# A language-model tower on one core: the causal mask moved from TensorE to GpSimd, and the last network written out without a loop

### What is the reference?

```python
# causal attention: x of [2, 2048, 128]
logits = jnp.einsum('bhqd,bhkd->bhqk', q, k) * scale
causal = jnp.triu(jnp.ones((t, t), dtype=bool), 1)
logits = jnp.where(causal, -jnp.inf, logits)
attn = jax.nn.softmax(logits, axis=-1)
out = jnp.einsum('bhqk,bhkd->bhqd', attn, v)
...
# last network: 4096 tokens, 8 experts of 128 -> 512 -> 128
leaf_probs = _leaf_probs(flat_x, rw, rb)              # [n, 8]
h = jnp.einsum('nd,edh->neh', flat_x, w1) + b1[None]
h = jax.nn.gelu(h, approximate=False)
y = jnp.einsum('neh,ehd->ned', h, w2) + b2[None]
out = jnp.einsum('ned,ne->nd', y, leaf_probs)
```

### What was edited?

The keys-first mask matmul is removed. ScalarE's exp now runs on the unmasked scores, and GpSimd then sets the part of the probability tile above the diagonal to zero in place, with an affine select on a 128x128 block of 32-bit numbers; the product with the values waits for GpSimd on diagonal tiles and for ScalarE on others. The last network is written out without a loop: the transposes of a chunk come five blocks into the next one, the residual add three blocks into it, and the ring of hidden tiles has six places instead of four. Only the eight sets of probabilities that are read are loaded.

```diff
-HB = 4
+HB = 6
+NH = NC * HK
+ADD1 = LAG1 + 1
+TURN1 = LAG1 + 2
...
# SyncE, the last network
+            def load_weights(c):
+                if c >= 2:
+                    sp.wait_ge(weighed, (c - 1) * HK)
+                sp.dma_start(pbc[:, c % 2], leaf_rows.ap()[:, c * CH:(c + 1) * CH].partition_broadcast(P)).then_inc(pbc_loaded[c % 2], 16)
...
-            with sp.Fori(0, NC // 2) as i:
-                for s in range(2):
-                    sp.wait_ge(yout_ready, i * 2 + (s + 2))
-                    sp.dma_start(a["out"]..., yout[:, s]).then_inc(yout_stored[s], 16)
-                    if s == 0:
-                        sp.wait_ge(weighed, (i * 2 + 1) * HK)
-                        sp.dma_start(pbc[:, 0], leaf_rows2(i * 2 + 2)).then_inc(pbc_loaded[0], 16)
-                    else:
-                        sp.wait_ge(weighed, (i * 2 + 2) * HK)
-                        sp.dma_start(pbc[:, 1], leaf_rows2(i * 2 + 3)).then_inc(pbc_loaded[1], 16)
-            for s in range(2):
-                sp.wait_ge(yout_stored[s], 16 * (NC // 2 + 1))
-                sp.wait_ge(pbc_loaded[s], 16 * (NC // 2 + 1))
+            for c in range(NC):
+                if c + 2 < NC:
+                    load_weights(c + 2)
+                sp.wait_ge(yout_ready, c + 1)
+                sp.dma_start(a["out"]...[c], yout[:, c % 2]).then_inc(yout_stored[c % 2], 16)
+            for s in range(2):
+                sp.wait_ge(yout_stored[s], 16 * (NC // 2))
...
# VectorE
+            for n in range(NH + ADD1):
+                c, k = divmod(n, HK)
+                if n < NH:
+                    if k == 0:
+                        dve.wait_ge(pbc_loaded[c % 2], 16 * (c // 2 + 1))
+                    dve.wait_ge(gelu_done, n + 1)
+                    h = hid[:, n % HB, :]
+                    nc.vector.tensor_tensor(h, h, pbc[:, c % 2, k // KF, :], ALU.mult).then_inc(weighed, 1)
+                if c > 0 and k == ADD1 - 1:
+                    y = c - 1
+                    dve.wait_ge(used, HK * c)
+                    if y > 0:
+                        dve.wait_ge(yT_mm, y)
+                    nc.vector.tensor_tensor(yT, bank[3 + y % 2], hT[:, y * CH:(y + 1) * CH], ALU.add).then_inc(yT_ready, 1)
...
# GpSimd, the attention
+            for u in range(UN):
+                for i in range(CB):
+                    for k in range(TC * i, TC * (i + 1)):
+                        j, q0 = exp_tiles(i)[k]
+                        n = tiles_before(u, i) + k
+                        pool.wait_ge(exp_done, n + 1)
+                        diag = PT[n % WR][:, q0:q0 + P]
+                        nc.gpsimd.affine_select(diag, diag, [[1, P]], ALU.is_ge, 0.0, base=0, channel_multiplier=-1).then_inc(masked, 1)
...
# TensorE, the attention
-                diag = j >= TC * i
                 last = nc.tensor.matmul(out[:, q0:CH], KS[0:KROWS, u % RING, j * P:(j + 1) * P],
                                         QS[0:KROWS, u % RING, i * CH + q0:(i + 1) * CH], start=True, stop=True)
-                if diag:
-                    last = nc.tensor.matmul(out[:, q0:q0 + P], identb, mask_kq, start=False, stop=True, skip_group_check=True)
                 last.then_inc(st_ready, 1)
...
-                    pe.wait_ge(exp_done, n + 1)
+                    if j >= TC * i:
+                        pe.wait_ge(masked, (u * CB + i) * TC + j - TC * i + 1)
+                    else:
+                        pe.wait_ge(exp_done, n + 1)
...
# TensorE, the last network
+            for n in range(NH + TURN1 + 1):
+                c, k = divmod(n, HK)
+                if n < NH:
+                    if n >= 4:
+                        pe.wait_ge(gelu_done, n - 3)
+                    nc.tensor.matmul(hidden_bank(n), f1[:, k // KF, (k % KF) * P:(k % KF + 1) * P], xnT[:, c * CH:(c + 1) * CH],
+                                     start=True, stop=True).then_inc(hid_mm, 1)
+                if LAG1 <= n < NH + LAG1:
+                    y, q = divmod(n - LAG1, HK)
+                    if q == 0:
+                        if y >= 2:
+                            pe.wait_ge(yT_ready, y - 1)
+                        nc.tensor.matmul(bank[3 + y % 2], fb2, leafT[:, y * CH:(y + 1) * CH], start=True, stop=False)
+                    pe.wait_ge(weighed, n - LAG1 + 1)
+                    nc.tensor.matmul(bank[3 + y % 2], f2[:, q // KF, q % KF, :], hid[:, (n - LAG1) % HB, :],
+                                     start=False, stop=(q == HK - 1)).then_inc(used, 1)
+                if c > 0 and k == TURN1:
+                    y = c - 1
+                    pe.wait_ge(yT_ready, y + 1)
+                    if y > 0:
+                        pe.wait_ge(yout_ready, y)
+                    for t in range(TC):
+                        last = nc.tensor.transpose(bank[5][:, t * P:(t + 1) * P], yT[:, t * P:(t + 1) * P], ident[:, :])
+                    last.then_inc(yT_mm, 1)
```

More of the change, by code:

```diff
@@ L235, in tower @@
         mask_qk = arena_b[:, 3584:3648].bitcast(BF16)
-        mask_kq = arena_b[:, 3648:3712].bitcast(BF16)
-        masks = arena_c[:, 5632:5888].rearrange("p (k c) -> p k c", k=2)
+        masks = arena_c[:, 5632:5760]
         identb = arena_b[:, 3712:3776].bitcast(BF16)
@@ L268, in tower @@
         leaf3 = arena_b[:, 5632:5632 + NT * 8].rearrange("p (t i) -> p t i", i=8)
-        leaf_rows = nc.dram_tensor("leaf_rows", [E, N + 2 * CH], F32, kind="Internal")
+        leaf_rows = nc.dram_tensor("leaf_rows", [E, N], F32, kind="Internal")
         loaded, tok_loaded, loaded0, zeroed = sem("loaded"), [sem(f"tok_loaded{b}") for b in range(B)], sem("loaded0"), sem("zeroed")
@@ L306, in tower @@
         st_ready, exp_done, pv_done, ot_copied, otT_ready, otT_read = sem("st_ready"), sem("exp_done"), sem("pv_done"), sem("ot_copied"), sem("otT_ready"), sem("otT_read")
-        o_done, oT_ready = sem("o_done"), sem("oT_ready")
+        o_done, oT_ready, masked = sem("o_done"), sem("oT_ready"), sem("masked")
         loaded5, node_mm, node_ready, node_sig = sem("loaded5"), sem("node_mm"), sem("node_ready"), sem("node_sig")
@@ L343, in hidden_bank @@
             return bank[(0, 1, 2, 6)[m % 4]]
-        def leaf_rows2(c):
-            return leaf_rows.ap()[:, bass.ds(c * CH, CH)].partition_broadcast(P)
         blk = ctx.enter_context(nc.Block())
@@ L451, in _ @@
             sp.wait_ge(leaf_stored, 16)
-            def load_weights(c, s):
-                sp.dma_start(pbc[:, s], leaf_rows.ap()[:, bass.ds(c * CH, CH)].partition_broadcast(P)).then_inc(pbc_loaded[s], 16)
-            load_weights(0, 0)
+            def load_weights(c):
+                if c >= 2:
+                    sp.wait_ge(weighed, (c - 1) * HK)
+                sp.dma_start(pbc[:, c % 2], leaf_rows.ap()[:, c * CH:(c + 1) * CH].partition_broadcast(P)).then_inc(pbc_loaded[c % 2], 16)
+            load_weights(0)
             sp.wait_ge(leafT_copied, NC)
             sp.dma_start(leaf_rows.ap()[:, CH:N], leafT[:, CH:N]).then_inc(leaf_stored, 16)
-            sp.dma_start(leaf_rows.ap()[:, N:N + 2 * CH], leafT[:, 0:2 * CH]).then_inc(leaf_stored, 16)
-            sp.wait_ge(leaf_stored, 48)
-            load_weights(1, 1)
-            with sp.Fori(0, NC // 2) as i:
-                for s in range(2):
-                    sp.wait_ge(yout_ready, i * 2 + (s + 2))
-                    sp.dma_start(a["out"].rearrange("(c t p) d -> c p t d", t=TC, p=P)[bass.ds(i * 2 + s, 1)].rearrange("c p t d -> (c p) t d"),
-                                 yout[:, s]).then_inc(yout_stored[s], 16)
-                    if s == 0:
-                        sp.wait_ge(weighed, (i * 2 + 1) * HK)
-                        sp.dma_start(pbc[:, 0], leaf_rows2(i * 2 + 2)).then_inc(pbc_loaded[0], 16)
-                    else:
-                        sp.wait_ge(weighed, (i * 2 + 2) * HK)
-                        sp.dma_start(pbc[:, 1], leaf_rows2(i * 2 + 3)).then_inc(pbc_loaded[1], 16)
+            sp.wait_ge(leaf_stored, 32)
+            load_weights(1)
+            for c in range(NC):
+                if c + 2 < NC:
+                    load_weights(c + 2)
+                sp.wait_ge(yout_ready, c + 1)
+                sp.dma_start(a["out"].rearrange("(c t p) d -> c p t d", t=TC, p=P)[c], yout[:, c % 2]).then_inc(yout_stored[c % 2], 16)
             for s in range(2):
-                sp.wait_ge(yout_stored[s], 16 * (NC // 2 + 1))
-                sp.wait_ge(pbc_loaded[s], 16 * (NC // 2 + 1))
+                sp.wait_ge(yout_stored[s], 16 * (NC // 2))
         def centre_bank(n, c):
@@ L877, in _ @@
             then(nc.vector.tensor_scalar(bqk[:, 0:1], bqk[:, 0:1], 0.25, None, ALU.mult))
-            for dst, src in ((mask_qk, masks[:, 0, :]), (mask_kq, masks[:, 1, :]), (identb, ident[:, :])):
+            for dst, src in ((mask_qk, masks), (identb, ident[:, :])):
                 nc.vector.tensor_copy(dst, src)
@@ L973, in _ @@
                 nc.vector.tensor_copy(leafT[:, c * CH:(c + 1) * CH], bank[1 + c % 2][0:E, :]).then_inc(leafT_copied, 1)
```

(21 more changed lines are left out.)

### Where does the old version spend its time?

One profiled execution on the slowest core, in us unless ns is written; L12 is line 12 of the kernel. 1 busy time (PEld: TensorE's weight loads), 2 busy tenths in 40 slices (PEclk: granted clock), 3 DMA queues, 4 the chain that ended last, 5 costly groups with the idle time before them and its releaser, 6 DMA issues.

```text
span 1827.9 us, 29294 instructions
## 1 busy us (share of the span) xinstructions
PE 1673.5 (92%) x9516; PEld 908.7 (50%) x9517; DVE 952.6 (52%) x2017; ACT 829.0 (45%) x1729; POOL 161.6 (9%) x153
## 2 busy tenths in 40 slices
PE   6797879999699976799999999999889999999997
PEld 4655745664389864424444444443454444444443
DVE  6524476615144443697787887873233433334332
ACT  4243233334255542416666666667523443434432
POOL 0000000001740616600000000000000000000000
PEclk9899999999899996859999999999989999999999
DMA  6000000040132311320000101002030011201111
GB/s 217 2 1 1 7 1 1 1 199 29 63 90 63 99 52 48 135 80 29 23 32 20 35 19 36 19 2 93 2 96 26 27 52 52 52 4 47 52 52 52
DMA packets 69333, 87.21 MB, mean 48 GB/s; under 512 B 9557, under 2 KB 51802, under 8 KB 68074
## 3 DMA queue, kind: packets, MB, share of 16 engines
q1 hardware_dynamic: 65138, 77.51, 13.4%
q0 software_dynamic: 4096, 8.40, 1.6%
HBM read 62.45 MB, written 23.23 MB: 47 GB/s over the span
## 4 chain that ended last, share of the span: by engine, by line
PE 81%; DVE 6%; POOL 4%; issue 3%; ACT 3%; DMA 2%; SPq 0%; DVEq 0%; ACTq 0%; POOLq 0%
PE high L1515 10%; PE low L1592 9%; PE low L1480 6%; PE low L1600 6%; PE high L1600 6%; PE low L1413 4%; PE high L1422 4%; PE high L1497 4%; PE high L1592 3%; DVE arena_c L939 2%; PE high L1328 2%; PE low L1497 2%; PE high L1523 2%; POOL arena_c L1173 2%; POOL xbuf L1166 2%
## 5 line engine op out<-in xcount | busy, mean ns | idle before, releaser
L939 DVE TENSOR_REDUCE arena_c<-low 128x1 f32<-128x512 f32 (+3 forms) x640 | 351.0, 601 | 92.5 <-PE low L1480 69.7
L981 DVE TENSOR_TENSOR arena_b<-arena_b,arena_a 128x512 f32<-128x512 f32 x256 | 176.9, 692 | 264.0 <-ACT arena_b L1148 258.6
L1131 ACT ACTIVATE arena_c<-high 128x512 f32<-128x512 f32 (+3 forms) x426 | 212.7, 539 | 79.7 <-PE high L1497 42.1
L1480 PE MATMUL low<-arena_a 96*128 96x512 bf16 (+3 forms) x640 | 235.7, 376 | 8.6 <-DMA arena_a<-qk_parts 6.2
L1148 ACT ACTIVATE arena_b<-low,arena_b 128x512 f32<-128x512 f32 x192 | 132.0, 687 | 185.2 <-PE low L1592 185.2
L1592 PE MATMUL low<-xnT,arena_a 128*128 x384 | 196.0, 595 | 1.4 <-DVE arena_c L973 1.4
L1515 PE MATMUL high<-arena_c,arena_b 128*32 128x512 f32 (+3 forms) x1280 | 189.7, 540 | 1.2
L1131 ACT ACTIVATE arena_c<-low 128x512 f32<-128x512 f32 x214 | 115.5, 540 | 87.7 <-PE low L1500 64.7
L1497 PE MATMUL high<-arena_a 99*128 99x512 bf16 (+3 forms) x426 | 146.6, 350 | 4.5 <-ACT arena_c L1131 4.5
L1093 ACT ACTIVATE arena_b<-low,arena_b 128x128 f32<-128x128 f32 x320 | 91.5, 368 | 111.6 <-PE low L1413 111.6
L1480 PEld LDWEIGHTS low<-arena_a 96*128 96x128 bf16 x640 | 63.4, 99 | 154.5 <-DVE arena_c L939 104.4
(11 more groups left out here) (270 smaller groups left out, 2294.6 us busy)
## 6 DMA issues: line engine op xcount, KB each, us to landing
arena_a<-leaf_rows SPq DMA_DIRECT2D x10, 2048.0 KB, 9.5
arena_a<-in_w SPq DMA_DIRECT2D x4, 2048.0 KB, 18.8
qk_parts<-arena_b SPq DMA_DIRECT2D x16, 384.0 KB, 3.4
arena_a<-qk_parts SPq DMA_DIRECT2D x32, 192.0 KB
xbuf<-arena_b SPq DMA_DIRECT2D x2, 2560.0 KB, 21.7
arena_b<-xbuf SPq DMA_DIRECT2D x80, 64.0 KB
ybuf<-arena_b SPq DMA_DIRECT2D x80, 64.0 KB
arena_a<-qk_parts SPq DMA_DIRECT2D x32, 128.0 KB
```

The lines of the kernel that those rows point to most:

```text
L939: nc.vector.tensor_reduce(pm[:, v % 2, qt, s:s + 1], bank[n % SB][:, 0:w], X, ALU.max).then_inc(s1_read, 1)
L981: nc.vector.tensor_tensor(h, h, pbc[:, s, k // KF, :], ALU.mult).then_inc(weighed, 1)
L1131: nc.scalar.activation(PT[n % WR][:, q0:CH], bank[SB + n % SB][:, q0:CH], ACT.Exp).then_inc(exp_done, 1)
L1480: last = nc.tensor.matmul(out[:, 0:w], QS[0:KS_ROWS, u % RING, qt * P:(qt + 1) * P], KS[0:KS_ROWS, u % RING, CH * s:CH * s + w], start=Tru ...
```

### How long did it take before?

| what | us |
|---|---|
| median of three runs | 1835.67 |
| profiled execution, its own time | 1829.72 |
| its span | 1827.9 |
| busy in the span: PE, DVE, ACT, POOL | 1673.5, 952.6, 829.0, 161.6 |
| stretch 1150 to 1200 (attention), busy of 50: PE, DVE, ACT, POOL | 49.82, 39.87, 32.29, 0.00 |
| stretch 1500 to 1550 (last network), busy of 50: PE, DVE, ACT, POOL | 49.00, 20.05, 19.14, 0.00 |
| granted TensorE clock in both stretches, of full speed | 1.00 |
| first and last start of the keys-first mask matmul (L1500), 256 of them | 810.6, 1302.0 |
| from issue to landing, last store of the output (256 KB) | 2.5 |
| from issue to landing, last load of the probabilities (2048 KB) | 9.8 |

### Faster or slower?

The edit saved 1.2% of the run time.

The changed kernel took 1812.7 us, the median of four runs (1810.8 to 1814.42); the kernel before, timed beside it, 1834.74 us (1833.13 to 1836.81). The ratio is 0.9879, with a 95% interval of 0.9862 to 0.9896: faster by 22 us, and between 19 and 25 us by the interval. The prediction was 1809 us in a range of 1801 to 1821.

What follows compares the result with a forecast made beforehand. TensorE was taken to bound both changed stages (busy 49.82 of 50 us in the attention, 49.00 of 50 in the last network). Gains of 12 + 7 + 8 = 27 us take 1835.7 to 1809 us, range 1801 to 1821.

Steps and rivals of the forecast that it cites:

- the attention: Attention stage: 256 removed mask matmuls, each holding TensorE 0.06 us, make 15 us, of which 12 us were counted as gain.
- the chunk ends: Last network: VectorE's residual add, 0.99 us of TensorE idle, goes under the next chunk's matmuls at seven boundaries: 7 us.
- the end of the kernel: Span's end: without the unread probability load issued at 1817.63, the end comes at about 1819.9 instead of 1827.9: 8 us.
- The start of the network: Start of the last network: waits for the first probabilities as before; no gain or loss counted.
- rounds of four long maxima: Attention: rounds where VectorE sets the pace once TensorE is quicker, so 12 us of the 15 come back.
- GpSimd's select: Attention, diagonal tiles: a select of 128 columns takes 0.3 to 0.5 us; up to about 1 us each should cost nothing.
- The way to the other side: Attention: selects of 2.1 us, 538 us against the stage's 491, make TensorE wait: 1868 us; slower by over 0.2%: chance 0.04.

### Why was the prediction right in direction and range, and where it missed?

The prediction was 27 us of gain, as 12 from the attention, 7 from the chunk ends and 8 from the end of the kernel; measured were 22 us (1834.74 to 1812.7 us, ratio 0.9879, interval 0.9862 to 0.9896). The two profiles show 18.4 us of it in the changed stages.

**The main cause of the gain is the last network**, with 10.1 of these 18.4 us; 7.8 come from the attention. The network's 10.1 are 9.1 at the chunk ends and 8.5 at the end, less 7.5 that its start lost.

**The end**: the kernel before issued a 2 MB load of probabilities that nobody reads behind its last store, and its span ended when that landed, 13.3 us behind the last matmul of the network; in the changed kernel it is 4.8 us. Taking only the useless loads from the kernel before gave 7.2 us (interval 3.7 to 10.5), and 8.2 us in that stretch. The prediction said 8, for this reason. That step was right.

**The chunk ends**: the step was that VectorE's residual add, for which TensorE waited 0.99 us at each chunk's end, goes under the next chunk, seven times, for 7 us. The network from its first product to its last matmul became 6.9 us shorter. That agreement is in part luck. At full clock, which it had with the row distance of the table put back, it became 9.1 us shorter (457.98 to 448.87 us), 1.3 at each boundary; 2.2 us of this went again to a slow clock at the start. The term was too small because the profile's 0.99 us of idle time begin at the modelled end of a matmul, 0.59 us after its start, while in a steady run the next one starts 0.43 us after it. In the kernel before, from the last second matmul to the transpose:

```profile
1408.51 0.59 PE L1600 MATMUL low<-arena_b,arena_a 128*128 128x512 f32 x1
1410.10 0.66 PE L1606 MATMUL high<-ident,arena_b 128*128 128x128 f32 x4 [0.99 <-DVE arena_b L984]
```

These are 1.59 us, so the wait costs 1.16 of the 1.3. After the change TensorE has no idle time left at the seven boundaries. The reason is read from the traces: no run moved the add alone, and the loop went and the ring of hidden tiles grew together with it.

**The start of the network is the step that failed.** The prediction said that the start of the stage "waits for the first probabilities as before", and so put it at nothing. It does wait for them, but they come 5.3 us later: the load takes 14.7 us instead of 9.5. The change had also cut the table in HBM from 5120 columns to 4096, for the columns were there only for the useless loads, and so the distance between two of its eight rows fell from 20,480 to 16,384 bytes. TensorE then stood for 7.0 us, and came back at 1.2 GHz, half its other level of 2.4, which cost 2.2 us more (pairs of matmuls of 1.87 and 1.70 us, where the stage has 0.86). With only the old row distance put back in the changed kernel the load took 9.1 us, TensorE's wait 0.8 us, the clock did not fall, these two stretches were 7.8 us shorter, and the kernel took 1804.6 us (ratio 0.9867, 0.9833 to 0.99; the interval overlaps that of the changed kernel, so it is the trace that shows it). No run changed the size of the table without its row distance. The Trainium skill, "DMA: Bandwidth & Descriptors", section "Latency and other measured facts", tells of copies that slow down at row distances of large powers of two, measured from 512 KiB on, and, at 4 MiB, of full rate again with 4 KiB of padding. Here rows of 16 KiB against rows of 20 KiB did it, in a read that is broadcast to all partitions: the trace agrees in kind, and whether the mechanism is the same no run here shows.

**The attention**: the step was 256 masks of 0.06 us, 15 us, of which 12 would come. The price of a mask was right, 0.057 us from start to start. The part that comes was mis-sized: 7.8 us. The direction of the reason was right (VectorE sets the pace in places), but the place was not the one that the prediction named, rounds of four long maxima: the only round with four maxima of 512 columns gave back 0.21 us of the 0.23 of its four masks. What kept the rest is mostly one fixed chain. In the third of a unit's ten rounds, (1,1), TensorE's first value product waits for a reduction on VectorE that stands behind two maxima, and comes 1.98 us into the round with the masks or without them, so that four of a unit's sixteen masks gave nothing; two rounds without masks became 0.12 and 0.08 us longer. With only this reduction put in front of the second maximum a unit took 30.47 us instead of 30.70, which is the share of four masks; with the reduction, the reciprocal and the scaling all put in front of the round's maxima it took 31.13, since TensorE then waited for a free bank. Both have the same TensorE work.

**GpSimd's select** was to cost nothing up to 1 us. It takes 0.29 us. Without it a unit took 30.62 instead of 30.70 us, 1.3 us in the whole attention, so it is hidden but for 0.08 us. These lie in the round behind VectorE's scaling, which reads two tiles in SBUF and takes 525 ns when a select is under way and 425 when none is or when it begins before the select. That this is the cause is read from the traces and was not tried by itself. The way to the other side, a slow select, did not come about.

In sum, 12 + 7 + 8 became 7.8 + 9.1 + 8.5, less 7.5 that the prediction did not have (5.3 for the load, 2.2 for the clock), and some 0.5 from the steps between the stages: 18.4 in the profiles. That the total came within the range is helped by two misses that go against each other, the chunk ends too small and the start at nothing. With the attention part alone undone the kernel took 1823.21 us (ratio 0.9946, 0.9915 to 0.9976), 10 us less than before, and its attention took what it took before. What stays open is the difference between these 18.4 and the 22 us of the medians. The profiled execution of the kernel before was faster (1829.72 us) than all its runs timed beside the change, its runs at other times went from 1827.9 to 1840.04 us, and stretches that no kernel here touches differ by up to 3.7 us from kernel to kernel.

### What carries over to other kernels?

Read what a span ends with: a load that nobody needs costs its whole landing time when it is issued last. When a DRAM scratch tensor changes its size, compare the landing times of everything that reads it; the size of a row is part of the access pattern. And when work is taken from the busiest engine, look for the chains of fixed length in each round, from that engine through another one and back: rounds that such a chain fills give nothing, and the busy shares don't show it.

### What did the runs show of the hardware that was not expected?

A 2048 KB load of eight rows of 2 KB, read by all 128 partitions, moved at about 180 GB/s with a row pitch of 16,384 bytes and at about 350 GB/s with 20,480. The two lines are the DMA engines' busy tenths and the GB/s in 40 slices of 1338 to 1360 us of the changed kernel, in which two such loads run:

```profile
DMA  0010005666156466759994999999550005655656
GB/s 0 0 26 4 0 22 197 168 182 93 60 227 197 149 194 186 182 171 186 97 82 130 268 179 179 175 175 93 201 227 0 0 4 182 179 175 168 171 171 190
```

and these the same with the pitch put back, 1332 to 1350 us:

```profile
DMA  0000000000000200068999999799993996000079
GB/s 0 0 0 0 0 0 0 0 0 0 0 0 0 36 0 0 0 64 332 387 396 369 332 391 237 264 191 309 319 232 50 378 405 246 14 0 0 27 250 382
```

The stores of the result, which run beside such a load, took 3.7 us at the one pitch and 2.3 at the other. GpSimd's affine select of 128x128 32-bit numbers took 294 ns in the mean. Begun 0.09 us behind a VectorE multiplication of two tiles in SBUF it took 0.49 us; such a multiplication begun 0.04 us behind a select took 0.525 us instead of 0.425.
